# Products with V of the last three attention units, split by columns around the fourth score product

**Trace summary.** The page is one execution under the profiler, slowest core; times in us unless marked ns, Lnnn a source line. Parts: engine busy times, 40 slices in busy tenths (PEclk is TensorE's granted clock), DMA queues, the critical chain, the costliest instruction groups (busy, mean ns, idle before and its releaser), DMA issues.

```text
span 415.8 us, 5915 instructions; the slowest of 8 cores (410.9 to 415.8 us)
## 1 busy us (share of the span) xinstructions
PE 355.7 (86%) x2215; PEld 207.1 (50%) x2215; DVE 263.8 (63%) x762; ACT 165.0 (40%) x331; POOL 44.5 (11%) x35
## 2 busy tenths in 40 slices
PE   0879788559887388999999989989999999999993
PEld 0235455336643144444334324423587678779962
DVE  0298949974883957799999951424464643642376
ACT  1487650114001245555554558858312242050050
POOL 8426142024100202000000000000000000000000
PEclk9969999885888689999999999969999999995698
DMA  7910000015650344400000000000000000000000
GB/s 183 319 60 0 2 1 2 0 52 155 180 172 2 116 112 133 99 1 3 1 2 2 1 2 0 2 1 2 2 0 2 0 0 2 0 2 0 2 0 26
DMA packets 12075, 17.01 MB, mean 41 GB/s; under 512 B 1040, under 2 KB 10896, under 8 KB 11664
## 3 DMA queue, kind: packets, MB, share of 16 engines
q1 hardware_dynamic: 11904, 16.17, 13.4%
q10 hardware_dynamic: 144, 0.48, 0.4%
HBM read 11.60 MB, written 4.98 MB: 40 GB/s over the span
## 4 chain that ended last, share of the span: by engine, by line
PE 67%; DVE 19%; DMA 4%; issue 4%; ACT 3%; POOL 1%; SPq 0%; DVEq 0%; ACTq 0%
DVE neg L1188 11%; PE front_psum L680 7%; PE front_psum L1503 7%; PE front_psum L1512 7%; PE front_psum L704 6%; PE front_psum L626 5%; PE front_psum L458 4%; PE front_psum L464 3%; DMA mamba_in_constants<-in_mamba_in 2%; PE front_psum L471 2%; PE front_psum L595 1%; ACT shared L899 1%; PE front_psum L527 1%; PE front_psum L1810 1%; DMA kst<-k_parts 1%
## 5 line engine op out<-in xcount | busy, mean ns | idle before, releaser
L899 ACT ACTIVATE shared<-front_psum 128x512 f32<-128x512 f32 (+3 forms) x192 | 81.7, 496 | 66.4 <-PE front_psum L708 47.8
L1188 DVE TENSOR_REDUCE neg<-front_psum 128x1 f32<-128x512 f32 (+3 forms) x152 | 92.3, 654 | 19.7 <-PE front_psum L629 17.0
L680 PE MATMUL front_psum<-shared,vst 128*32 128x512 f32 (+3 forms) x384 | 42.0, 510 | 0.0
L626 PE MATMUL front_psum<-kst,late_queries 128*128 128x512 bf16 (+3 forms) x128 | 37.7, 343 | 1.2 <-DVE neg L1188 0.6
L704 PE MATMUL front_psum<-late_queries,kst 128*128 128x512 bf16 (+3 forms) x128 | 34.9, 356 | 0.9
L1503 PEld LDWEIGHTS front_psum<-moe_late_constants,qst 128*128 128x128 f32 x256 | 29.4, 192 | 2.9 <-issue 2.7
L1503 PE MATMUL front_psum<-moe_late_constants,qst 128*128 128x128 f32 x256 | 29.8, 275 | 0.0
L1512 PE MATMUL front_psum<-ta,moe_constants 128*128 128x512 f32 x64 | 29.8, 595 | 0.0
L626 PE MATMUL front_psum<-kst,qst 128*128 128x128 bf16 (+3 forms) x64 | 18.9, 339 | 10.8 <-DVE neg L1188 8.4
L458 PE MATMUL front_psum<-latent_bf_constants 128*128 128x384 bf16 x135 | 26.3, 338 | 0.0
L708 PE MATMUL front_psum<-latent_bf_constants 128*128 128x128 bf16 x128 | 25.9, 222 | 0.0
(11 more groups left out here) (362 smaller groups left out, 576.3 us busy)
## 6 DMA issues: line engine op xcount, KB each, us to landing
q_parts<-xbc SPq DMA_DIRECT2D x6, 384.0 KB, 2.6
k_parts<-xbc SPq DMA_DIRECT2D x6, 384.0 KB, 3.5
kst<-k_parts SPq DMA_DIRECT2D x4, 432.0 KB
latent_constants<-in_latent SPq DMA_DIRECT2D x1, 1377.5 KB, 13.5
moe_constants<-in_moe SPq DMA_DIRECT2D x1, 1358.5 KB, 17.4
moe_late_constants<-in_moe_late SPq DMA_DIRECT2D x1, 1024.0 KB, 11.3
qst<-q_parts SPq DMA_DIRECT2D x2, 432.0 KB
late_queries<-q_parts SPq DMA_DIRECT2D x2, 432.0 KB
```

The lines of the kernel that those rows point to most:

```text
L626: last = nc.tensor.matmul(out, qst[hf][:, e, pair, t * P:(t + 1) * P], kst[:, e, pair, part * 512:part * 512 + width], start=True, stop=no ...
L680: last = nc.tensor.matmul(ps[32 * c:32 * c + 32, ACC, q0:512], vst[:, j, 4 * g + c, :], pt[:, u % 2, c, q0:512], start=(j == 0), stop=(m = ...
L899: nc.scalar.activation(pt[:, u % 2, c, q0:512], ps[:, bank, q0:512], ACT.Exp, scale=float(AD) ** -0.5).then_inc(exp_done, 1)
L1188: nc.vector.tensor_reduce(neg[:, n % 2, part, at:at + (heads - 1) * G + 1:G], ps[:, max_uses[u][0], 0:heads * width].rearrange("p (c w) -> ...
```

**Timings so far.**

- time, median of 3: 417.61 us (416.87 to 418.83)
- the profiled execution's own time: 417.67 us
- its span, slowest core (core 0): 415.8 us
- spans of the 8 cores: 410.9 to 415.8 us
- busy: TensorE (PE): 355.7 us, 86%
- busy: VectorE (DVE): 263.8 us, 63%
- busy: ScalarE (ACT): 165.0 us, 40%
- exponentials L899: 192, 81.7 us busy, mean 496 ns
- products with V L680: 384, 42.0 us busy, mean 510 ns
- score products L704, late queries: 128, 34.9 us busy, mean 356 ns
- chain that ended last: PE 67%, DVE 19%, DMA 4%, issue 4%, ACT 3%

**Task.**

```python
q = (x @ Wq.T).reshape(b, t, N_HEADS, HEAD_DIM).transpose(0, 2, 1, 3)     # 16 heads of 8
latent = layernorm(x @ Wdkv.T, ln_g, ln_b)
k = (latent @ Wuk.T).reshape(b, t, N_HEADS, HEAD_DIM).transpose(0, 2, 1, 3)
v = (latent @ Wuv.T).reshape(b, t, N_HEADS, HEAD_DIM).transpose(0, 2, 1, 3)
q, k = apply_rope(q), apply_rope(k)
scores = jnp.einsum('bhqd,bhkd->bhqk', q, k) / np.sqrt(HEAD_DIM)
scores = jnp.where(jnp.tril(jnp.ones((t, t), dtype=bool)), scores, -jnp.inf)
attn = jax.nn.softmax(scores, axis=-1)
out = jnp.einsum('bhqk,bhkd->bhqd', attn, v).transpose(0, 2, 1, 3).reshape(b, t, D_MODEL)
return out @ Wo.T                                                          # t = 1024
```

**Patch.**

`products` can now do one of two equal parts of the columns; only the first part waits, and only the second signals. From the second step on in each of the units 5, 6 and 7, the first part is issued ahead of a step's fourth score product and the second part behind it. The first step of each unit, and the last products of unit 7, are whole as before. Columns and arithmetic are the same; 21 groups of four products become 42.

```diff
--- before.py
+++ after.py
@@ -667,19 +667,31 @@
                     last.then_inc(oT_done, 1)
                     backs.append(n)
 
-                def products(n, m):
+                def products(n, m, part=0, parts=1):
                     hf, g = n // NG, n % NG
                     u, (j, q0) = before(n, exps) + m, exps[hf][m]
-                    pe.wait_ge(exp_done, 4 * (u + 1))
-                    if j == 0:
-                        after(pe, acc_read, n)
-                    if u == 0:
-
-                        pe.wait_ge(lat_ready, STEPS)
+                    if part == 0:
+                        pe.wait_ge(exp_done, 4 * (u + 1))
+                        if j == 0:
+                            after(pe, acc_read, n)
+                        if u == 0:
+
+                            pe.wait_ge(lat_ready, STEPS)
+                    width = (512 - q0) // parts
+                    columns = slice(q0 + part * width, q0 + (part + 1) * width)
                     for c in range(4):
-                        last = nc.tensor.matmul(ps[32 * c:32 * c + 32, ACC, q0:512], vst[:, j, 4 * g + c, :],
-                                                pt[:, u % 2, c, q0:512], start=(j == 0), stop=(m == len(exps[hf]) - 1))
-                    last.then_inc(pv_done, 1)
+                        last = nc.tensor.matmul(ps[32 * c:32 * c + 32, ACC, columns], vst[:, j, 4 * g + c, :],
+                                                pt[:, u % 2, c, columns], start=(j == 0 and part == 0),
+                                                stop=(m == len(exps[hf]) - 1 and part == parts - 1))
+                    if part == parts - 1:
+                        last.then_inc(pv_done, 1)
+
+                def products_behind(n, m, part, parts):
+
+                    if m >= 1:
+                        products(n, m - 1, part, parts)
+                    elif n > 0:
+                        products(n - 1, len(exps[(n - 1) // NG]) - 1, part, parts)
 
                 def exponentials(n):
                     hf, g = n // NG, n % NG
@@ -696,7 +708,10 @@
                         pe.wait_ge(v_ready, STEPS)
                     for m, (j, q0) in enumerate(exps[hf]):
                         u = before(n, exps) + m
+                        parts = 2 if n >= LAST - 1 and m >= 1 else 1
                         for c in range(4):
+                            if c == 3 and parts == 2:
+                                products_behind(n, m, 0, 2)
                             k, over = st_uses[4 * u + c]
                             after(pe, exp_done, over)
                             out = ps[:, k, q0:512]
@@ -709,10 +724,7 @@
                             last.then_inc(st_done, 1)
                             if c % 2 == 1:
                                 yield
-                        if m >= 1:
-                            products(n, m - 1)
-                        elif n > 0:
-                            products(n - 1, len(exps[(n - 1) // NG]) - 1)
+                        products_behind(n, m, parts - 1, parts)
                         yield
                         if m == BACK and n > 0:
                             rows_back(n - 1)
```

**Predicted.** A TensorE-ScalarE loop was taken to bound the kernel, TensorE alone in units 6 and 7. Unit 5 -0.8 us, units 6 and 7 +2.1 less 0.6, clock +0.1: about +0.7 on 417.6; forecast 418.2 us, range 416.2 to 420.2.

**Effect.** The edit cost 0.98% of the run time.

The kernel with the change takes 421.74 us, median of 4 (421.06 to 422.44), against 417.24 us before in the same comparison (median of 4, 416.48 to 418.83): a ratio of 1.0098, with an interval of 1.0063 to 1.0133. It is 4.5 us slower.

What follows compares the result with a forecast made beforehand.

Steps and rivals of the forecast that it cites:

- Its terms: Unit 5 -0.8 us; units 6 and 7 +2.1 us, less 0.6 us for short waits; a split at lower clock +0.1 us.
- TensorE is the limit in units 6 and 7: Four banks turn there, products (0.99 us) and scores (0.97 us) follow without a gap, so there is nothing to fill.
- 0.15 us besides, which a second group pays again: Units 5 to 7: each group of products costs 0.15 us beyond its columns; 14 steps of units 6 and 7 give +2.1 us.
- The gain in unit 5: Last four steps of unit 5: 4 x (0.15 - 0.35) = -0.8 us, from filling a gap less the second group's cost.
- The gap: Unit 5, third head's mask product to fourth head's score product: 0.36 us, about 0.35 us counted as filled per step.
- The 0.6 us that I took off units 6 and 7 for short waits: Deducted from their +2.1 us for short waits in narrow steps and around the experts' work.

**Why the prediction was wrong.**

The forecast was 418.2 us, with a range of 416.2 to 420.2 us, and some 0.7 us slower than before. (Its terms add up to +0.8 us on 417.6 us, 418.4 us; the slip is small beside the miss.) Measured were 421.74 us against 417.24 us, 4.5 us slower. The direction of the sum was right, its size was not.

The main cause: TensorE pays about 0.25 us each time that it goes from the score products (bf16, whole array) to the products with V (float32, four strips of 32 columns) and back (a turn), and the change adds 21 such turns. In unit 7 a full step went from 1.96 us to 2.22 us, products from 0.99 to 0.57 + 0.57 us and scores from 0.97 to 0.32 + 0.75 us. Shown by experiment: with the two parts of the products in unit 7 kept behind the fourth score product and one more score product added, it took 1.22 us with the added one ahead of both parts and 1.46 us with it between them, and unit 7 took 1.5 us more for six such steps. The Trainium skill, "TensorEngine Tiling (Array Packing)", Key Properties, states that "Changing tiling mode (not just tile) drains the TensorE"; the traces agree in that a turn costs, that a second group with no turn does not (1.00 us against 0.99 us), and that a change of type alone does not: before the change, four scores took 0.86 us behind float32 work on the whole array and 0.97 us behind strips. That a drain is what fills the time no run here shows.

Point by point:

- That TensorE is the limit in units 6 and 7, so that only the price counts there, was right.
- "0.15 us besides, which a second group pays again" is the step that failed: the price was put on the group, and at 0.15 us. It belongs to the turn, and is 0.25 us. The 0.15 us was read from the products alone, as what a group takes beyond its columns; another 0.10 us stands beside it in the scores. That part stood in the rows of before too: four scores took 0.97 us where one by itself adds 0.22 us; I did not divide. With the products split in the same way but both parts behind the fourth score, so with no turn more, the price was zero and the kernel took 416.16 us against 417.94 us before, a difference that its interval (0.9904 to 1.0013) does not tell from none.
- The gain in unit 5 was forecast at 0.8 us and is 0.3 us. The gap was filled as foreseen, but it was about 0.32 us and the turn that fills it takes 0.25 us, so a step gains 0.07 us: 2.22 us against 2.30 us for the one of 384 columns, and so in each of the last four. With the split in unit 5 alone the stretch from the last row maximum to the ternary sums shrank from 30.2 to 29.9 us.
- The 0.6 us that I took off units 6 and 7 for short waits was not there. Unit 7 lost the full seven times 0.25 us. Unit 6 lost more than seven turns: the stretch from the last row maximum, late in unit 5, to the end of unit 6 grew by 1.9 us, so unit 6 by about 2.2 us, given the 0.3 us that unit 5 gained, where seven turns are 1.75 us. The profile shows a new wait there: the first part of the products stands in front of the fourth score and waits 0.7 us for the copy of the accumulating bank, which other work covered before. From unit 6's first score to the end of these products passed 5.01 us instead of 4.30 us, of which some 0.45 us are beyond the turn. No run isolated it.
- What I had not considered at all is the clock. In the 123 us behind unit 7, where no instruction changed, a stretch at 1.2 GHz lasted 20.5 us instead of 17.1 us, on all eight cores, and the whole took 124.9 us instead of 123.3 us, 1.6 us more. It needs neither split products nor more turns: one core of a kernel that was only delayed, with no split, has it too, and so do seven of eight cores of the kernel with one more score product ahead of both parts, with no turn more than before. What sets it stays open.

With what the length of that half clock goes can be read over the 64 cores of all eight traces (one execution of each kernel), setting its start against the experts' first product:

| half clock began, us after the experts' first product | it lasted, us | the unchanged rest, us | cores |
|---|---|---|---|
| 79.2 to 80.3 | 20.5 | 124.9 to 125.0 | 22, of six kernels |
| 80.9 to 82.4 | 17.1 | 123.2 to 124.0 | 29, of six kernels |
| 78.6 to 78.7 | 23.9 | 126.5 | 3, of two kernels |
| 80.7 to 80.8 | 27.3 | 128.0 to 128.1 | 5, of one kernel |
| 78.7 to 79.0 | 30.7 | 129.7 to 129.8 | 5, of three kernels |

All cores before are in the second row, all cores after in the first. Different kernels share a row and one kernel spreads over several, so the instant, not the code of the change, goes with the length; which way is not simple, as the bands are not in the order of the lengths and two of them touch. That is an association over traces; no run moved the arrival alone by a chosen amount and got the length that was forecast (the one that tried, with 3.6 us of delay, got the short one on seven cores). The Trainium skill, "TensorE: Matmul & The Clock Gate", Part 1, What's actually happening, says of the matmuls at a kernel's start that how many run at the lower clock varies from run to run with the gate's phase. These traces show variation of this sort late in a kernel: 17.1 to 30.7 us at half clock, and 123.2 to 129.8 us, for one unchanged piece of program.

The account: 1.9 us from the last row maximum to the ternary sums, 1.8 us in unit 7 (core 1) and 1.6 us of clock are 5.3 us on like cores. Against the forecast's terms (+0.8 us) that is 1.4 us for 14 turns at 0.25 instead of 0.15 us, 0.6 us that was taken off and was not there, 0.5 us less gain in unit 5, 0.4 us for the wait in unit 6 and 1.6 us of clock. The slowest cores differ by 4.4 us, mainly since the slowest core before came to the last row maximum 0.7 us later than the slowest core after. That the change causes the clock's part is not shown; for the turns' part it is.

**What to carry to other kernels.**

Price a change of order by what stands next to what: before splitting a group of matmuls around others of another shape, compare how long a group takes behind its like and behind the other kind, for both kinds, and multiply the sum by the turns added. A gap of 0.3 us filled at a price of 0.25 us is hardly a gain, and every step without a gap pays in full. Compare an unchanged stretch of the same core in both traces before crediting a difference to the change: here it moved by 1.6 us, and by up to 6.4 us in other runs, on the clock alone.

**What the runs showed of the hardware.**

- Four strips of 32 columns side by side, split into halves of their width, cost nothing while they stay together: 1.00 us for sixteen pieces against 0.99 us for eight.
- A turn from score products to strips and back took 0.24 to 0.26 us: four score products of 512 columns took 0.86 us behind float32 work on the whole array and 0.97 us behind a group of strips, and a group of strips of 256 columns 0.57 us between score products, where two in a row took 1.00 us.
- The change between bf16 and float32 on the whole array cost nothing: four scores in 0.86 us and eight float32 products of 128 columns behind them in 0.89 us, at 0.22 and 0.11 us each. The cost came with strips of 32 columns, behind bf16 and float32 alike (0.99 us for a group in both places).
- The late half clock began 78.6 to 82.4 us behind the same instruction on all 64 cores and lasted 17.1 to 30.7 us. TensorE was busy throughout it on every one of them, and had no idle gap above 0.8 us in the 10 us ahead of it. A difference below 1% of such a kernel can be clock alone: with the split in unit 5 alone the changed stretch was 0.3 us shorter and the kernel 0.76% slower.
